# Sums to rows, gate, both norms, PReLU and the second node tables as one stage in units of four tiles

### Which function is being tuned?

```python
def _L0_gnn_ref(feat, src, dst, ...):          # layer 1
    q = (feat @ Wq + bq).reshape(n, H, D); k = ...; v = ...
    ...                                        # edge softmax of q[src] . k[dst]
    agg = segment_sum(v[src] * sa, dst).reshape(n, HID)
    skip = feat @ Ws + bs
    g = sigmoid(concatenate([skip, agg, skip - agg], -1) @ Wg + bg)
    rst = g * skip + (1.0 - g) * agg
    rst = (rst - mu) * rsqrt(var + 1e-05) * gamma + beta
    return where(rst >= 0, rst, alpha * rst)

def _L1_gnn_ref(X, X_edge, ...):               # layer 2
    h_src = X @ W_src.T; h_dst = X @ W_dst.T
    e_src = (h_src * attn_src).sum(-1); e_dst = (h_dst * attn_dst).sum(-1)   # per head
    ...                                        # two edge softmaxes, sums over edges
    return h_dst + h_neigh + h_edge_agg

h = maximum(_layernorm(x), 0.0);  x = x + _L0_gnn_ref(h, src, dst, ...)
h = maximum(_layernorm(x), 0.0);  x = x + _L1_gnn_ref(h, edge_attr_128, ...)
```

### Which lines change?

The three phases between the edge passes become one, `update`. A unit is four tiles (a quad, 512 columns), a chunk five units. Each engine runs 40 ticks, written out without loops; in a tick it does one step for each of several units at fixed distances, so that the unit that is gated now is normalised six ticks later and has its table rows made 15 ticks later. The skip rows and x are loaded by chunk. The gate is applied in another form: ScalarE scales the transposed sums by 1 - g as it takes them out of PSUM, and one VectorE operation per tile adds g times the skip row. GpSimd takes over beta and the negative side of the PReLU. ScalarE, not VectorE, copies the source rows out of PSUM. Stores go out once per unit. `node_tables` keeps layer 1's path alone.

```diff
-        def sums_to_rows(name):
...
-        def gate_and_norm():
...
-        def node_tables(layer):
+        def node_tables():
...
-            if layer == 1:
...
+        def update():
+            Q, CQ = NT // GT, 5
+            CH, n = Q // CQ, CQ * GT
+            TO_NORM, TO_PRELU, TO_STATS, TO_HIDDEN, TO_OUT = 6, 7, 8, 14, 15
+            AHEAD = CQ + 1
...
+            prod = [carve(GE) for _ in range(2)]
+            out = [carve(GT * E) for _ in range(2)]
...
+            ps_z, ps_A, ps_T = psum[0], (psum[1], psum[2]), psum[3]
+            ps_src, ps_dst = (BANKS[:, at:at + 2, 0:2 * E].rearrange("p b (t e) -> p b t e", e=E) for at in (4, 6))
...
+                    for k, (to, of) in enumerate(((wg, A["Wg"].rearrange("n a -> (n a)")), (bg, A["bg"]), (gamma, A["gamma"]), (beta, A["beta"]), (alpha, A["alpha"]))):
+                        sp.dma_start(to, of.partition_broadcast(P)).then_inc(s_wg, 16)
+                    for k in range(2):
+                        sp.dma_start(wg_agg[:, k:k + 1], A["Wg"][(k + 1) * D:(k + 2) * D, :]).then_inc(s_wg, 16)
+                    def load(c):
+                        sp.dma_start(t3(skip)[:, tiles(c), :], ks_table[:, D:2 * D].rearrange("(t p) d -> p t d", p=P)[:, tiles(c), :]).then_inc(s_skip[c], 16)
+                        sp.dma_start(X[:, tiles(c), :], A["x"].rearrange("(t p) d -> p t d", p=P)[:, tiles(c), :]).then_inc(s_xin[c], 16)
+                    load(0)
+                    for k, w in enumerate(("W_src", "W_dst")):
+                        sp.dma_start(weights[:, k * E:k * E + D], A[f"{w}_T"]).then_inc(s_w, 16)
+                        sp.dma_start(w_plain[k], A[w]).then_inc(s_w, 16)
+                    sp.wait_ge(s_zero, 1)
+                    for k, w in enumerate(("attn_src", "attn_dst")):
+                        for h in range(H):
+                            sp.dma_start(blockdiag[k][h * HD:(h + 1) * HD, h:h + 1], A[w][h:h + 1, :].rearrange("a d -> d a")).then_inc(s_heads, 16)
+                    for c in range(1, CH):
+                        load(c)
+                    for q in range(Q):
+                        rows = slice(q * GE, (q + 1) * GE)
+                        sp.wait_ge(s_src, q + 1)
+                        sp.dma_start(hs_table[rows, :].rearrange("(t p) e -> p t e", p=P), out[q % 2].rearrange("p (t e) -> p t e", e=E)).then_inc(s_stored[q % 2], 16)
+                        sp.wait_ge(s_dst, q + 1)
+                        sp.dma_start(xh_table[rows, :].rearrange("(t p) d -> p t d", p=P), X[:, q * GT:(q + 1) * GT, :]).then_inc(s_spilled, 16)
+                        if q % CQ == CQ - 1:
+                            c = q // CQ
+                            sp.wait_ge(s_split, (c + 1) * (2 * PARTS - 1))
+                            sp.dma_start(ed_table[c * n * P:(c + 1) * n * P, :].rearrange("(t p) k -> p t k", p=P),
+                                         parts[:, tiles(c), :, :].rearrange("p t q h -> p t (q h)")).then_inc(s_spilled, 16)
+                    for k in range(2):
+                        sp.wait_ge(s_stored[k], (Q + 1 - k) // 2 * 16)
+                    sp.wait_ge(s_spilled, (Q + CH) * 16)
                 @block.gpsimd
                 def _(pool):
                     pt = nc.gpsimd.tensor_tensor
+                    def product(q):
+                        if q % CQ == 0:
+                            pool.wait_ge(s_skip[q // CQ], 16)
+                        if q >= 2:
+                            pool.wait_ge(s_dot, q - 1)
+                        pt(t3(prod[q % 2]), t3(quad(skip, q)), over(wg[:, 0:D]), ALU.mult).then_inc(s_prod, 1)
+                    def affine(q):
+                        y = t3(quad(skip, q))
+                        pool.wait_ge(s_norm, (q + 1) * GT)
+                        pt(y, y, over(gamma), ALU.mult).then_inc(s_gamma, 1)
+                        pool.wait_ge(s_gamma, q + 1)
+                        pt(y, y, over(beta), ALU.add).then_inc(s_beta, 1)
+                        pool.wait_ge(s_beta, q + 1)
+                        nc.gpsimd.tensor_scalar(quad(SUM, q), quad(skip, q), 0.0, alpha, ALU.min, ALU.mult).then_inc(s_low, 1)
+                    def onto_x(q):
+                        if q % CQ == 0:
+                            pool.wait_ge(s_xin[q // CQ], 16)
+                        pool.wait_ge(s_prelu, q + 1)
+                        pt(x_quad(q), x_quad(q), quad(skip, q), ALU.add).then_inc(s_x, 1)
+                    pool.wait_ge(s_wgskip, 1)
+                    for q in range(AHEAD):
+                        product(q)
+                    for tick in ticks():
+                        if live(tick + AHEAD):
+                            product(tick + AHEAD)
+                        if live(tick - TO_NORM):
+                            affine(tick - TO_NORM)
+                        if live(tick - TO_PRELU):
+                            onto_x(tick - TO_PRELU)
+                @block.tensor
+                def _(pe):
+                    def gate_sums(q):
+                        if q % CQ == 0 and q:
+                            pe.wait_ge(s_z, q // CQ)
+                        for t in four(q):
+                            last = nc.tensor.matmul(ps_z[:, t:t + 1], tile(SUM, t), wg_agg[:, 0:1], start=True, stop=True)
+                        last.then_inc(s_zmm, 1)
+                    def sums_to_rows(q):
+                        if q >= 2:
+                            pe.wait_ge(s_part, (q - 1) * GT)
+                        for j, t in enumerate(four(q)):
+                            last = nc.tensor.transpose(tile(ps_A[q % 2], j), tile(SUM, t), ident[:, :])
+                        last.then_inc(s_A, 1)
+                    def hidden_T(q):
+                        pe.wait_ge(s_h, (q + 1) * GT)
+                        if q:
+                            pe.wait_ge(s_hT, q)
+                        for j, t in enumerate(four(q)):
+                            last = nc.tensor.transpose(tile(ps_T, j), tile(SUM, t), ident[:, :])
+                        last.then_inc(s_T, 1)
+                    def products(q):
+                        pe.wait_ge(s_hT, q + 1)
+                        if q:
+                            pe.wait_ge(s_src, q)
+                            pe.wait_ge(s_dst, q)
+                        for j, t in enumerate(four(q)):
+                            nc.tensor.matmul(ps_src[:, j // 2, j % 2, :], tile(skip, t), weights[:, 0:E], start=True, stop=True)
+                            last = nc.tensor.matmul(ps_dst[:, j // 2, j % 2, :], tile(skip, t), weights[:, E:2 * E], start=True, stop=True)
+                        last.then_inc(s_mm, 1)
+                    pe.wait_ge(s_wgskip, 2)
+                    for q in range(AHEAD):
+                        gate_sums(q)
+                    pe.wait_ge(s_w, 4 * 16)
+                    pe.wait_ge(s_heads, 2 * H * 16)
+                    for k in range(2):
+                        nc.tensor.matmul(psum[4][:, k * H:(k + 1) * H], w_plain[k], blockdiag[k], start=True, stop=True).then_inc(s_we, 1)
+                    for tick in ticks():
+                        if live(tick):
+                            sums_to_rows(tick)
+                        if live(tick + AHEAD):
+                            gate_sums(tick + AHEAD)
+                        if tick == TO_OUT:
+                            pe.wait_ge(s_ready, 1)
+                        if live(tick - TO_OUT):
+                            products(tick - TO_OUT)
+                        if live(tick - TO_HIDDEN):
+                            hidden_T(tick - TO_HIDDEN)
                 @block.scalar
                 def _(act):
+                    def exponentials(c):
                         act.wait_ge(s_z, c + 1)
+                        nc.scalar.activation(z[:, tiles(c)], z[:, tiles(c)], ACT.Exp, scale=-1.0).then_inc(s_exp, 1)
+                    def roots(k, c):
+                        act.wait_ge(s_var[k], c + 1)
+                        nc.scalar.activation(var[k][:, tiles(c)], var[k][:, tiles(c)], ACT.Sqrt).then_inc(s_std[k], 1)
+                    def agg_part(q):
+                        act.wait_ge(s_A, q + 1)
+                        act.wait_ge(s_gate, q // CQ + 1)
+                        for j, t in enumerate(four(q)):
+                            nc.scalar.activation(tile(SUM, t), tile(ps_A[q % 2], j), ACT.Copy, scale=other[:, t:t + 1]).then_inc(s_part, 1)
+                    def normal(q):
+                        act.wait_ge(s_aff[0], q // CQ + 1)
+                        for t in four(q):
+                            nc.scalar.activation(tile(skip, t), tile(skip, t), ACT.Identity, bias=shift[0][:, t:t + 1], scale=scale[0][:, t:t + 1]).then_inc(s_norm, 1)
+                    def hidden(q):
+                        act.wait_ge(s_aff[1], q // CQ + 1)
+                        for t in four(q):
```

(199 more changed lines are left out.)

144 lines of the change are left out of this document (5 added, 139 removed).

### Where does the old version spend its time?

How to read it: one execution, slowest core, us unless ns; L and a number is a source line. 1 busy time by engine, 2 the same in 40 slices (tenths; PEclk the granted TensorE clock), 3 DMA queues, 4 the chain that set the end, 5 groups by cost and what they waited for, 6 DMA issues and landing times. The chain is left out here.

```text
span 5055.7 us, 103054 instructions
## 1 busy us (share of the span) xinstructions
PE 3403.7 (67%) x23782; PEld 2982.9 (59%) x23783; DVE 3341.0 (66%) x9454; ACT 1943.1 (38%) x4313; POOL 3290.6 (65%) x3357
## 2 busy tenths in 40 slices
PE   0856666666666666667103488878888888888886
PEld 0355565555565665556102277777777777777775
DVE  5546666666666666666685267777777777777776
ACT  0523333333333333334133244444444444444444
POOL 0077777777777777773350277777777777777771
PEclk9978888878888778887557689999999999999997
DMA  4665565555555565652401655555555555555554
GB/s 125 215 176 167 167 169 167 169 168 169 168 167 169 168 169 169 167 165 64 106 0 57 95 126 121 119 119 118 118 118 121 121 118 119 118 118 119 121 120 120
DMA packets 898714, 681.19 MB, mean 135 GB/s; under 512 B 440125, under 2 KB 742322, under 8 KB 898355
## 3 DMA queue, kind: packets, MB, share of 16 engines
q1 hardware_dynamic: 765547, 349.89, 27.1%
q0 software_dynamic: 133120, 330.78, 25.4%
HBM read 628.32 MB, written 51.80 MB: 135 GB/s over the span
## 5 line engine op out<-in xcount | busy, mean ns | idle before, releaser
L588 POOL DMA_INDIRECT ARENA<-qv_table,ARENA x1664 | 1576.5, 947 | 746.9 <-issue 485.3
L588 POOL DMA_INDIRECT ARENA<-hs_table,ARENA x1664 | 1584.1, 952 | 701.1 <-issue 486.6
L672 PE MATMUL banks<-ARENA 128*128 128x128 f32 x9984 | 1526.2, 311 | 476.9 <-ACT SUM L733 366.6
L672 PEld LDWEIGHTS banks<-ARENA 128*128 128x128 f32 x9984 | 1385.6, 220 | 556.1 <-issue 554.9
L829 DVE TENSOR_TENSOR ARENA<-ARENA,banks 128x512 f32<-128x512 f32 (+1 forms) x832 | 784.7, 943 | 3.1 <-issue 1.1
L705 ACT ACTIVATE ARENA<-banks 128x512 f32<-128x512 f32 (+1 forms) x832 | 498.9, 600 | 696.4 <-PE banks L609 602.3
L798 DVE TENSOR_TENSOR ARENA<-ARENA,banks 128x512 f32<-128x512 f32 x416 | 285.6, 687 | 713.0 <-DMA ARENA<-qv_table,ARENA 590.0
L733 ACT COPY SUM<-banks 128x512 f32 x416 | 243.7, 586 | 1042.4 <-DVE ARENA L842 1042.4
L625 PE MATMUL banks<-ARENA 128*128 128x132 f32 x3328 | 643.8, 327 | 0.0
L618 PEld LDWEIGHTS banks<-ARENA 128*128 128x128 f32 x3328 | 574.9, 245 | 56.3 <-issue 22.6
L618 PE MATMUL banks<-ARENA 128*128 128x128 f32 x3328 | 569.4, 328 | 16.8 <-DVE ARENA L798 9.3
(11 more groups left out here) (169 smaller groups left out, 3423.1 us busy)
## 6 DMA issues: line engine op xcount, KB each, us to landing
ARENA<-ks_table SPq DMA_DIRECT2D x1664, 64.0 KB
ARENA<-in_xe_T SPq DMA_DIRECT2D x416, 256.0 KB
ARENA<-qv_table,ARENA POOLq DMA_INDIRECT x1664
ARENA<-flag_table SPq DMA_DIRECT2D x416, 64.0 KB
ARENA<-hs_table,ARENA POOLq DMA_INDIRECT x1664
ARENA<-ed_table SPq DMA_DIRECT2D x1664, 3.0 KB
qv_table<-ARENA SPq DMA_DIRECT2D x100, 128.0 KB
ks_table<-ARENA SPq DMA_DIRECT2D x100, 128.0 KB
```

The source lines that it names most:

```text
L588: pool.indirect_dma_start(out=ring[k][:, j * width:j * width + row], out_offset=None, in_=table, in_offset=bass.IndirectOffsetOnAxis(ap=in ...
L672: last = nc.tensor.matmul(at, tile(msg[r % 2], j * S + s), tile(onehot[r % 2], j), start=j == 0, stop=j == GT - 1, skip_group_check=True)
```

### How long did it take before?

| | |
|---|---|
| median of three runs | 5059.11 us (5056.64 to 5061.02) |
| profiled execution, time | 5057.51 us |
| profiled execution, span | 5055.7 us |
| PE busy | 3403.7 us, 67% |
| DVE busy | 3341.0 us, 66% |
| POOL busy | 3290.6 us, 65% |
| ACT busy | 1943.1 us, 38% |

### What did the forecast say?

Stages run in turn between the edge passes were taken as the bound; overlapped, 220 us steady, 60 partly filled ticks, 25 start and 5 last stores make 310 for 478 us, gain 168: 4891 us, range 4840 to 4945.

### What happened to the run time?

Change in run time: -4.1%.

The kernel takes 4853.78 us (4852.36 to 4854.42, four runs) against 5060.07 us before on the same chip: ratio 0.9593, 95% interval [0.9581, 0.9605], a gain of 206.3 us. The profiled execution has a span of 4850.6 us.

The account below looks back on a forecast made before the run.

Parts of the forecast that it names:

- overlap of stages: Between the edge passes: stages run one after the other with no engine full; overlapping them in four-tile units gains 168 us.
- The stretch was taken as 478 us: Time between the two edge passes, all on the path, forecast to shrink from 478 to 310 us.
- A unit was put at 8.8 us: Steady part of the merged stage: 8.8 us for each four-tile unit, 25 units, 220 us.
- GpSimd's five passes: GpSimd's work on one unit: each 512-column pass a fifth of 5.57 us, so 5.6 us for five.
- the waits on other engines: Steady part: GpSimd and VectorE two-operand passes partly exclude each other and steps wait on others, within 8.8 us a unit.
- the 6.5 forecast: VectorE's work on one unit: four passes 2.3 us, eight statistics 2.4 us, with small operations some 6.5 us.
- Start, filling and draining: Ends of the merged stage: first loads and gates 25 us, partly filled ticks 60 us, last stores 5 us.
- loading by fifths: Before the gate: 31 us in which whole tables load and engines wait; loading by fifths lets this overlap.
- The dear passes of VectorE: Gate addition before the change: 7.9 us for 2560 columns against 2.8 us alone, put down to contention with GpSimd.
- less work for VectorE: Gate: one fused operation replaces product and addition, so VectorE loses work; these cost 7.9 us against 2.8 us alone.
- The rival that was named: Engines take turns inside each tick, 18.2 us a unit, 455 us for 25; kernel about 5096 us; slower given 0.03.

### Why was the prediction right, and where its terms were off?

The change makes one stage of sums to rows, gate, both norms and the second node tables, and passes 25 units of four tiles through it so that stages overlap. It was forecast to take 168 us off, to 4891 us in a range of 4840 to 4945; measured are 206 us off, 4853.8 us. The direction and the mechanism, overlap of stages, held; several sizes did not, and some 115 of the 206 us come from other parts of the change.

**The main cause.** The measured gain, taken apart by kernels that put back one more piece at a time:

| put back, on top of the line above | us | step |
|---|---|---|
| the change as it is | 4853.8 | |
| no overlap: gate, norm and tables one after the other | 4945.0 | 91 |
| stores tile by tile, eight for four tiles instead of two | 4969.9 | 25 |
| both tables loaded whole, and one store of the target terms (a small table of 24-byte rows) at the end | 5002.1 | 32 |
| the kernel before: other forms, three phases | 5060.1 | 58 |

Overlap across the stages is the largest part, 91 of 206 us. It works because each stage is held by another engine: run one after the other, VectorE is busy 83 of 97 us in the gate, GpSimd 144 of 160 us in the norm, TensorE 66 and ScalarE 63 of 99 us in the tables. Overlapped, GpSimd and VectorE run beside each other, 158 and 152 of 194.5 us busy. The 91 us are what the overlap of these three groups gives; inside a group the engines worked beside each other even then. But 57 us come from how data moves to and from memory, and the last 58 us no run took apart. The traces show where these lie. Between the last addition onto x and the first store of a table row the kernel before needs 46.9 us: VectorE takes the second norm's statistics in a pass of its own, busy 26 of the 32 us from 2675 to 2707 us, and the weights of the tables are loaded only after it. With all of the above put back the same step takes 10.8 us, as the statistics are taken beside the first norm and the weights loaded at the start. The table part is then 15 us shorter, since the same 200 stores go out in 101.5 us in place of 117.4; why the queue is faster there was not tried. Up to the last addition the two differ by only 4 us, so the new form of the gate, the rows turned beside it and the added GpSimd passes come to little in sum.

**The stretch was taken as 478 us; it was 503.7.** This step failed. It was read up to the last issue of a store. That store, 300 KB in rows of 24 bytes, landed 26.1 us later, and the next phase waited for it; 27.2 us lay between its issue and the next phase's first load. From the DMA issues of the kernel before, 2800 to 2862 us:

```profile
ed_table<-ARENA SPq DMA_DIRECT2D x1, 300.0 KB, 26.1
```

Stored in fifths, 8.6 us remain. Putting the single store back cost 17.0 us in that place of the trace (25.6 us for 8.6) and 13.0 us of the median. The Trainium skill (DMA: Bandwidth & Descriptors, Specifications) gives 512 bytes as the least transfer for full rate, and the trace agrees in direction: 24-byte rows took 24.3 us where 528-byte rows of nearly the same volume took 2.7 us. Of the 38 us by which the gain exceeds the forecast, some 26 are here: they stood in the kernel before and in no term of the sum.

**A unit was put at 8.8 us, 220 us for 25; it took 7.8 us, 194.5.** The term's size was off, and its make-up more so. GpSimd's five passes were put at 5.6 us a unit by the rate of its two-operand pass; they take 7.05 us, mostly because the pass with minimum and alpha takes 2.09 us, 1.7 times the two-operand ones. In turn the waits on other engines were put too high: 3.2 us a unit beyond GpSimd's passes, where it is idle 36 of the 194.5 us, 1.5 a unit (16 us of its products are done ahead of that part). That these errors partly cancel is luck. VectorE, 152 us over 25 units, is at 6.1 us, near the 6.5 forecast. GpSimd is the busiest engine, not the only bound: with that 2.09 us pass left out (and with it the negative side of the PReLU) the kernel took 4831.7 us, 22 us less for the 52 us taken from GpSimd.

**Start, filling and draining were put at 90 us and took 100.** The start took 33.4 us where 25 were forecast: six units of gate products go ahead of the first gate, and the sixth lies in the second fifth of the tables, for whose load GpSimd waits 7.6 us. Filling and draining with the last store took 25.6 and 41.5 us, 67 for 65 forecast. In sum 295 us for 310.

**That loading by fifths saves time on the path held.** With both tables loaded whole and nothing else put back, the kernel took 26.2 us more: the first gates were ready 11 us later, and TensorE then waited 14.7 us for small weights queued behind the tables. The prediction had no term for the number of stores, which set the pace of the second node tables before: the queue issued them there without waiting for anything, 4.7 us for the eight of four tiles, and eight instead of two put back, with the stages kept apart, cost 25 us.

**The dear passes of VectorE were rightly put down to contention with GpSimd.** In the kernel before, the same addition of 2560 columns shows both prices. Timeline of VectorE, before:

```profile
2475.17 2.83 DVE L1142 TENSOR_TENSOR SUM<-SUM,ARENA 128x2560 f32<-128x2560 f32 x1
...
2508.79 8.08 DVE L1142 TENSOR_TENSOR SUM<-SUM,ARENA 128x2560 f32<-128x2560 f32 x1
```

The first ran while GpSimd was idle, the second beside GpSimd's passes. The PReLU pass of the kernel after takes 0.67 us at the least and 1.75 at the most; here is a dear one, the pass of GpSimd that started 0.06 us ahead of it and GpSimd's next, in the timeline of the kernel after:

```profile
2584.20 1.27 POOL L1041 TENSOR_TENSOR ARENA<-ARENA 128x512 f32<-128x512 f32 x1
2584.26 1.75 DVE L1206 SCALAR_TENSOR_TENSOR ARENA<-ARENA,SUM 128x512 f32<-128x512 f32 x1 [2.79 <-POOL SUM L1035]
...
2585.42 1.54 POOL L1031 TENSOR_TENSOR ARENA<-ARENA 128x512 f32<-128x512 f32 x1
```

VectorE's pass ends 0.54 us after GpSimd's, most of its 0.67 us; and the pass that GpSimd begins next takes 1.54 us, where its least is 1.08. One of the two runs, then the other. The Trainium skill (SBUF — State Buffer, Terms) says of the port pair that VectorE and GpSimd share that it is held for a full instruction and that "the loser fully blocks"; the trace agrees. The prediction was wrong to call the fused gate pass, which takes the place of a product and an addition, less work for VectorE: alone, four tiles of it take 1.14 us, and two passes over the same columns twice a fifth of 2.82 us, 1.13 us. The two passes before were busy 39.5 and 35.1 us in all, the fused one 45.7: what VectorE saved there is waiting for GpSimd.

**The rival that was named did not occur.** By it GpSimd, VectorE and ScalarE would take turns on each unit, 18.2 us a unit, and the change would lose. 7.8 us were measured, and even with the three groups kept apart the stretch needed 388 us.

### What carries over to other kernels?

Before fusing stages, find the busiest engine of each: where it is another one in each, overlap pays up to the sum of the stages less the longest. Here that bound was 196 us (97, 160 and 99 us less 160), and 91 us came of it. Read the end of a stretch from the next phase's first instruction, not from the last issue, since a store of short rows can land 24 us later. Count the DMA issues of a stage: at about half a microsecond each, eight for four tiles were the limit of a stage whose engines had time to spare.

### What did the runs show of the hardware that was not expected?

- On GpSimd a one-operand pass with two operations and a scalar per partition (minimum, then alpha) over 512 float32 columns took 1.99 to 2.31 us, its two-operand product or sum 1.08 us at the least. The Trainium skill (GPSIMD Engine Reference, Engine selection) calls one-input operations roughly line-rate; here the measurement differs and decides. Whether the second operation or the per-partition scalar costs it was not tried.
- The landing of a store went by its rows more than by its volume: 300 KB in 12,800 rows of 24 bytes took 24.3 us, a fifth of it 7.4 us, 264 KB in 512 rows of 528 bytes 2.7 us.
- TensorE's granted clock was 0.50 of full speed, so 1.2 GHz, in the filling of the new stage, where the engine was busy 19 of 26 us; its mean was 0.66 in the steady part and 0.84 in the last rows, and with the three groups kept apart 0.91 in the table group. TensorE was not the busiest engine in the steady part, and no run here shows what its clock costs.
